# Two-layer AdaLN kernel: the projection's gated bias added by ScalarE as two biased copies instead of by GpSimd

**Trace summary.** The page is one execution under the profiler, slowest core; times in us unless marked ns, Lnnn a source line. Parts: engine busy times, 40 slices in busy tenths (PEclk is TensorE's granted clock), DMA queues, the critical chain, the costliest instruction groups (busy, mean ns, idle before and its releaser), DMA issues. The chain is left out here.

```text
span 2298.5 us, 30432 instructions
## 1 busy us (share of the span) xinstructions
PE 2127.3 (93%) x11280; PEld 1726.2 (75%) x11280; DVE 1417.2 (62%) x2620; ACT 1062.8 (46%) x1687; POOL 659.8 (29%) x460
## 2 busy tenths in 40 slices
PE   5899999999999999999999999983899999999865
PEld 5778878788788877887888778763677777777754
DVE  5466665666566666665666666542466777766664
ACT  4344444434444444344444444422556666565532
POOL 1123333333233333323333323231122323232211
PEclk8799999999999999999999999996999999999987
DMA  5000000000000000000000000001010111111000
GB/s 168 10 1 19 10 10 19 10 10 10 10 19 10 10 19 10 10 10 10 19 10 10 19 1 19 1 10 62 28 47 29 47 37 46 37 45 38 19 37 19
DMA packets 17983, 54.68 MB, mean 24 GB/s; under 512 B 3392, under 2 KB 3904, under 8 KB 17856
## 3 DMA queue, kind: packets, MB, share of 16 engines
q10 hardware_dynamic: 11520, 41.95, 5.2%
q1 hardware_dynamic: 6336, 11.06, 1.5%
HBM read 36.23 MB, written 16.78 MB: 23 GB/s over the span
## 5 line engine op out<-in xcount | busy, mean ns | idle before, releaser
L533 POOL TENSOR_TENSOR a_silu<-a_silu,a_route_w_spread 128x512 f32<-128x512 f32 x128 | 180.8, 1412 | 612.8 <-ACT a_silu L432 612.8
L432 ACT ACTIVATE a_silu<-a_bank 128x512 f32<-128x512 f32 x256 | 152.6, 596 | 319.1 <-PE a_bank L995 303.9
L537 POOL TENSOR_TENSOR a_act_sum<-a_silu 128x512 f32<-128x512 f32 x128 | 177.6, 1388 | 237.5 <-DVE a_silu L800 237.5
L443 ACT CAST a_act_sum_hi<-a_act_sum 128x512 fp32r<-128x512 f32 x128 | 79.0, 617 | 295.8 <-POOL a_act_sum L537 295.1
L792 DVE TENSOR_TENSOR a_silu<-a_bank,a_silu 128x512 f32<-128x512 f32 x128 | 88.3, 690 | 115.8 <-PE a_bank L52 115.8
L806 DVE TENSOR_TENSOR a_act_sum_lo<-a_act_sum,a_act_sum_hi 128x512 fp32r<-128x512 f32 x128 | 87.7, 685 | 103.6 <-ACT a_act_sum_hi L443 103.5
L796 DVE TENSOR_TENSOR a_act_lo<-a_silu,a_act_hi 128x512 fp32r<-128x512 f32 x128 | 122.1, 954 | 46.3 <-ACT a_act_hi L436 46.3
L800 DVE TENSOR_TENSOR a_silu<-a_bank,a_silu 128x512 f32<-128x512 f32 x128 | 87.5, 684 | 75.6 <-PE a_bank L995 74.4
L50 PE MATMUL a_bank<-a_h_hi,a_Wg_hi 128*128 128x512 f32 x256 | 112.9, 441 | 4.3 <-DVE mod L857 4.3
L993 PE MATMUL a_bank<-a_u_hi,a_B_hi 128*128 128x512 f32 x256 | 108.3, 423 | 0.0
L50 PE MATMUL a_bank<-a_h_hi,a_Wu_hi 128*128 128x512 f32 x256 | 102.7, 401 | 0.2 <-DVE a_silu L800 0.2
(11 more groups left out here) (341 smaller groups left out, 5979.8 us busy)
## 6 DMA issues: line engine op xcount, KB each, us to landing
a_x<-in_x ACTq DMA_DIRECT2D x16, 512.0 KB, 3.5
mid<-a_x ACTq DMA_DIRECT2D x16, 512.0 KB, 2.6
b_x<-mid ACTq DMA_DIRECT2D x16, 512.0 KB, 3.3
b_x_back<-mid ACTq DMA_DIRECT2D x16, 512.0 KB, 3.3
out<-b_x_back ACTq DMA_DIRECT2D x16, 512.0 KB, 2.6
a_route_w_spread<-in_wmod SPq DMA_DIRECT2D x4, 256.0 KB, 3.6
a_silu<-in_Wg SPq DMA_DIRECT2D x2, 512.0 KB, 4.6
a_silu<-in_wmod SPq DMA_DIRECT2D x4, 256.0 KB, 3.4
```

The lines of the kernel that those rows point to most:

```text
L432: act.activation(sg[:, j, :], gate_ps[:, :], ACT.Silu).then_inc(s["silu"], 1)
L533: pool.tensor_tensor(sg[:, 1, :], sg[:, 1, :], rwbs[:, p, 1, :], ALU.mult).then_inc(s["sw"], 1)
L537: pool.tensor_tensor(cb[:, :], sg[:, 0, :], sg[:, 1, :], ALU.add).then_inc(s["comb"], 1)
```

**Starting point.**

| what | value |
|---|---|
| time, median of 3 runs | 2299.95 us (2298.8 to 2301.47) |
| profiled execution, own time / span | 2300.25 us / 2298.5 us |
| PE (TensorE matmul) busy | 2127.3 us, 93% |
| DVE (VectorE) busy | 1417.2 us, 62% |
| ACT (ScalarE) busy | 1062.8 us, 46% |
| POOL (GpSimd) busy | 659.8 us, 29% |
| mean granted TensorE clock | 0.96 |

**Reference program.**

```python
# second layer; sa, ca, ga, sb, cb, gb come from the condition of each sample
h = layernorm(x) * (1 + ca) + sa
x = x + ga * attn(h)            # attn ends in:  out @ proj_w.T + proj_b
h = layernorm(x) * (1 + cb) + sb
x = x + gb * ffn(h)
```

**Change tried.** GpSimd's single addition over both feature tiles is taken out of its list. ScalarE does the same sum as two Identity activations of 128x512, each with the gated bias as its per-partition bias, between the epsilon copy (L1412) and the sigmoid of the conserved flows (L1416). The semaphore that VectorE waits for is now raised by ScalarE.

```diff
@@ GpSimd, turn @@
                 if 3 in live:
                     norm_rstd(pool, ln3, i3, minus_half)
-                if 2 in live:
-                    pool.wait_ge(s["x_back"], i2 * 16 + 16)
-                    pool.wait_ge(s["cur"], i2 + 1)
-                    xb = xbs[:, r2, :, :]
-                    pool.tensor_tensor(xb, xb, bc(curs[:, r2, 6 * KT:7 * KT].unsqueeze(2), [P, KT, T]), ALU.add).then_inc(s["xb"], 1)
@@ ScalarE, turn @@
                     act.activation(qke[:, :, :], qks[:, r, :, :], ACT.Identity, bias=eps[:, 0:1]).then_inc(s["qke"], 1)
+                if 2 in live:
+                    act.wait_ge(s["x_back"], i2 * 16 + 16)
+                    for m in range(KT):
+                        last = act.activation(xbs[:, r2, m, :], xbs[:, r2, m, :], ACT.Identity,
+                                              bias=curs[:, r2, 6 * KT + m:6 * KT + m + 1])
+                    last.then_inc(s["xb"], 1)
                 if 1 in live:
```

**Predicted.** The prediction took ScalarE's gapless stretch at each turn's end as the bound, VectorE and TensorE waiting behind it. It summed 14 x 1.15 + 0.5 = 16.6 us onto 2300 us and predicted 2316.5 us, range 2309 to 2323 us.

**Effect.** The kernel now needs 0.52% more time.

The changed kernel takes 2311.87 us (median of 4, 2310.88 to 2316.05) against 2299.38 us before (median of 4): ratio 1.0052, 95% interval 1.0040 to 1.0065, or +12.5 us. The profiled execution took 2312.62 us with a span of 2310.9 us.

The account below looks back on a forecast made before the run.

Parts of the forecast that it names:

- the end of a turn hangs on ScalarE: End of each second-layer turn: ScalarE runs gapless from epsilon copy to ReLU; VectorE waits 4.18 us, then TensorE 0.38 us.
- a pair of copies costs 1.15 us: ScalarE's gapless stretch: two 128x512 copies with a bias alone push everything behind them back by 1.15 us a turn.
- the pair costs this in 14 turns: In 14 of 16 turns the epsilon copy runs too and ScalarE is full, so each pays 1.15 us.
- the last two turns with a copy add 0.5 us: In the last two of 16 turns ScalarE has gaps, so the copies count 0.5 us for both.
- I expect nothing back from it: Removing GpSimd's 1.90 us addition a turn, its result used only near the turn's end, was to save nothing.
- its way to the other side: VectorE's middle of the turn gains 1.3 us without GpSimd's addition, against 1.15 us for copies: 2298 us; no separate chance.
- The forecast of 16.6 us: Total added time over the kernel before: 14 x 1.15 + 0.5 = 16.6 us.
- its main term: The copies in ScalarE's gapless stretch near the turn's end: 14 turns at 1.15 us each.

**Why the prediction was right, and where a step of it was wrong.**

The main cause of the slower time is the place of the two copies. They stand on the chain that ends every full turn of the second layer, in a stretch in which ScalarE has no gap, and VectorE and TensorE wait behind it. The same two copies moved to a 1.47 us gap of ScalarE earlier in the turn brought the kernel from 2311.9 us (2316.0 us in a second measurement) to 2292.8 us, the same as a kernel in which nobody adds the bias (2292.8 us). These 19 to 23 us hold the copies and the clock dips that came with the longer turns.

- That the end of a turn hangs on ScalarE, with VectorE and then TensorE behind it: right. VectorE's wait for the ReLU grew from 4.18 to 5.41 us and TensorE's at the next turn from 0.38 to 1.61 us.
- That a pair of copies costs 1.15 us: measured 1.23 us, from the start of the epsilon copy to that of the sigmoid (1.90 us before, 3.13 us after). A turn at full clock grew from 38.4 to 39.6 us. That the pair costs this in 14 turns: it did in 13, which makes 16.0 us; the turn of the first pair grew by 0.2 us.
- That the last two turns with a copy add 0.5 us: about 0.1 us; ScalarE's gaps there held the rest.
- "I expect nothing back from it", said of taking GpSimd's 1.90 us addition away: wrong, and the step that failed. In the last three turns that have it, the addition started just ahead of VectorE's 128x4 norm operation, which then took 1.85 instead of 0.16 us. TensorE, which needs the norm behind it, waited 3.9 us longer for it in sum (0.5, 1.7 and 1.7 us). With GpSimd's addition only moved later in its list in those three turns, the kernel before went from 2299.2 to 2292.9 us; with the addition left out it took 2292.8 us. The prediction named this sort of collision as its way to the other side, but placed it in the middle of every turn. There it cost nothing: VectorE's final addition of the feed-forward took 1.52 to 2.00 us instead of 1.42 us in most full turns before, but VectorE still had 0.5 to 2.2 us of waiting for TensorE behind it, and with the addition left out the full turns took 38.4 and 40.0 us as before.
- TensorE's clock was in no term of the sum. In the 12 full turns between the first and last it cost the changed kernel about 16 us (a dip in each, 1.35 us or a little more above the 39.6 us of a turn without one). The kernel before lost about 13 us to its own there, and the kernel with GpSimd's addition moved later, with a dip in every other turn, about 10 us. Near the end it went the other way: the changed kernel's first profiled execution ran its last 111 us at a mean granted clock of 0.82, the second its last 114 us at 0.77, and the medians lie 4 us apart.

The sum for the two first profiled executions, 12.4 us apart: 16.3 us for the copies, 3.9 us back from the collision, about 3 us more for the dips in the full turns and about 4 us less for the clock in the last turns and the end, and 1.0 us that arose ahead of the first copies. In the second measurement (16.7 us) the clock gave some 4 us less back. The forecast of 16.6 us was right in its main term; that the total held as well is in part luck, since the steps left out are of opposite sign: the collision and the clock at the end on one side, the added dips on the other.

The end itself, 12 products of TensorE and what follows, took 13.4 us in the kernel before and 10.9 us in the changed one, as the products ran at the lower clock before. It took 13.4 us in all three kernels in which GpSimd made the last additions at the old place, and 10.9 us in the five other profiled executions, so these 2.4 us seem to come with the collision. With the 3.9 us they make 6.3 us, near the 6.3 and 6.9 us that undoing the collision gave. How the one would lead to the other is not shown.

Two runs cost more than these terms explain. With the copies at the changed place and GpSimd's addition still made, the kernel took 2324.2 us, 24.6 us above the kernel before, which has the collision too: 8 us more than the copies. Putting GpSimd's addition back for the last two samples alone gave 2322.9 us, 7 to 11 us above the changed kernel, of which the collision explains 3.4 us. In both, the last turns had more time at the lower clock; the runs don't tell what sets that off.

The Trainium skill, "SBUF — State Buffer", section "Who interferes with whom", says that a VectorE instruction with two SBUF inputs contends with a GpSimd instruction that reads SBUF, that the lock on the shared ports is exclusive, and that issue order decides who blocks. The trace agrees: the 128x4 operation, with both inputs in SBUF, started 0.07 us after GpSimd's addition and ended within 0.03 us of it (1.85 us), while VectorE's product of a PSUM bank with an SBUF tile ran through the same kind of addition at its usual 1.22 us for two.

**What to carry to other kernels.**

When work moves to another engine, look for the place in that engine's list, not only for its load: the same 1.23 us of ScalarE cost 19 to 23 us over 14 full turns, clock dips included, in a gapless stretch ahead of the last wait of a turn, and nothing in a 1.47 us gap. When work leaves an engine, search the trace for instructions that last many times their usual time (0.16 and 1.85 us for one line), above all in the first and last turns of a pipeline, where the lists line up otherwise than in the steady state. And such an instruction can be freed by moving the other engine's work, without giving it to a third one: that alone was worth 6 us here.

**What the runs showed of the hardware.**

TensorE's granted clock fell from 1.00 to 0.50 in full turns in which TensorE was busy most of the time. The kernel before: the 6 us ahead of one fall, the dip itself, and the same 6 us of the turn ahead of that one (window, length; busy us of PE, PEld, DVE, ACT, POOL; granted clock, DMA share, GB/s):

```profile
1905.20:1911.20 6.00, 5.13 (x46) 4.68 (x43) 2.93 (x9) 5.58 (x7) 1.62 (x2) 1.00 0.42 132
1911.20:1914.60 3.40, 3.40 (x16) 3.21 (x15) 3.36 (x7) 0.18 (x1) 2.51 (x2) 0.50 0.19 76
1866.20:1872.20 6.00, 5.13 (x45) 4.09 (x37) 3.08 (x7) 4.98 (x7) 1.27 (x1) 1.00 0.34 98
```

TensorE was busy for 5.13 of the 6 us ahead of the fall, most of it with products of 128 columns or, for the norm's sums, of one column, and it had stood still for 0.87 us shortly before it. In the turn ahead of that one it did the same work at the same place, with the same wait of 0.87 us, and the clock stayed at 1.00. So what TensorE does in this stretch alone does not decide whether the clock falls. In most turns with a dip it fell at this place, in every other turn of the kernels of 38.4 and 40.0 us, and in 11 or 12 of the 12 full turns where the copies stood on the chain (41.0 us). A dip cost 1.6 us in the first and 1.35 us in the second. What decides whether a turn has one was not tried.
